# An attention and wavelet block: bias and two evictions moved to ScalarE, bias set-up moved behind the weights, last stores in longer rows

**Profile.** How to read it: one execution, slowest core, us unless ns; L and a number is a source line. 1 busy time by engine, 2 the same in 40 slices (tenths; PEclk the granted TensorE clock), 3 DMA queues, 4 the chain that set the end, 5 groups by cost and what they waited for, 6 DMA issues and landing times.

```text
span 514.8 us, 26265 instructions
## 1 busy us (share of the span) xinstructions
PE 441.1 (86%) x12018; PEld 249.2 (48%) x12018; DVE 417.4 (81%) x680; ACT 291.7 (57%) x432; POOL 123.5 (24%) x198
## 2 busy tenths in 40 slices
PE   0005899999999999899999999999999997899971
PEld 0005355545645536455655555554654664456540
DVE  3899887997989697787999699969996984535983
ACT  0641468638863767248763886467754884365521
POOL 7102000200271009200380018200920074004500
PEclk9999999999999999799999999999999999999996
DMA  7652240353297938884299729893797059713864
GB/s 181 140 114 69 73 115 4 87 129 105 47 174 172 223 82 141 184 211 135 35 184 209 204 54 158 201 216 88 122 208 177 5 91 195 180 40 50 152 135 164
DMA packets 31166, 67.58 MB, mean 131 GB/s; under 512 B 10224, under 2 KB 13648, under 8 KB 31056
## 3 DMA queue, kind: packets, MB, share of 16 engines
q1 hardware_dynamic: 23168, 45.66, 36.6%
q0 software_dynamic: 7168, 19.02, 21.0%
q10 hardware_dynamic: 720, 1.24, 0.7%
HBM read 31.76 MB, written 16.78 MB: 94 GB/s over the span
## 4 chain that ended last, share of the span: by engine, by line
PE 58%; DVE 27%; issue 5%; SPq 4%; ACT 3%; DMA 2%; DVEq 0%; ACTq 0%
PE scores L1153 21%; PE bank L1153 12%; PE scores L1181 6%; DVE inv_sum L1019 5%; DVE bn L750 4%; PE scores L1173 3%; PE group L1196 3%; PE group L1214 3%; PE group L1243 3%; DVE staged L798 3%; PE group L1202 2%; SPq L349 2%; DVE sums L813 2%; PE bank L1108 2%; DVE sums L809 2%
## 5 line engine op out<-in xcount | busy, mean ns | idle before, releaser
L383 POOL DMA_DIRECT2D x_all<-in_x x112 | 88.9, 2878 | 254.8 <-DVE x_all L957 254.8
L1153 PE MATMUL scores<-stack,w_conv 64*32 64x512 f16 x4608 | 134.1, 380 | 1.2 <-issue 0.7
L628 ACT ACTIVATE probs<-scores,t_unit 128x1024 f32<-128x1024 f32 x64 | 71.2, 1113 | 84.9 <-PE scores L1181 84.7
L1153 PEld LDWEIGHTS scores<-stack,w_conv 64*32 64x32 f16 x4608 | 64.4, 92 | 74.9 <-issue 17.9
L1019 DVE RECIPROCAL inv_sum<-group 128x256 f32<-128x256 f32 x32 | 55.8, 1745 | 20.9 <-PE group L1202 20.8
L1181 PE MATMUL scores<-quer,q_unit 32*64 32x256 f32 x1024 | 71.4, 393 | 0.0
L1153 PE MATMUL bank<-stack,w_conv 64*32 64x512 f16 (+1 forms) x2736 | 69.2, 346 | 1.0 <-DVE highs L787 0.9
L1153 PEld LDWEIGHTS bank<-stack,w_conv 64*32 64x32 f16 x2736 | 58.8, 92 | 15.6 <-issue 9.6
L1181 PEld LDWEIGHTS scores<-quer,q_unit 32*64 32x64 f32 x1024 | 33.2, 133 | 36.6 <-issue 28.7
L1196 PE MATMUL group<-probs,values 128*32 128x64 f32 x2048 | 42.8, 224 | 3.6 <-issue 1.9
L1202 PE MATMUL group<-probs,z_ones 128*32 128x128 f32 x1024 | 41.6, 275 | 4.8 <-issue 4.8
(11 more groups left out here) (133 smaller groups left out, 593.3 us busy)
## 6 DMA issues: line engine op xcount, KB each, us to landing
x_all<-in_x SPq DMA_DIRECT2D x128, 128.0 KB, 3.2
out<-x_all SPq DMA_DIRECT2D x120, 128.0 KB, 2.8
x_all<-in_x POOLq DMA_DIRECT2D x112, 128.0 KB, 6.4
stack<-staged SPq DMA_DIRECT2D x72, 132.0 KB, 3.9
stack<-staged POOLq DMA_DIRECT2D x24, 132.0 KB
stack<-staged SPq DMA_DIRECT2D x24, 99.0 KB, 3.7
out<-x_all ACTq DMA_DIRECT2D x8, 128.0 KB, 3.9
stack<-staged SPq DMA_DIRECT2D x24, 33.0 KB, 3.5
```

The source lines that it names most:

```text
L383: pool.dma_start(residual[C * q:C * q + C, at:at + RUN], x_rows[bass.ds(C * img.i, C), of:of + RUN], accum_op=ALU.add).then_inc(added, 16)
L628: nc.scalar.activation(probs[:, u % 2], scores[u % 2][:, :, :, :], ACT.Exp, scale=t_unit[:, :]).then_inc(exped, 1)
L1153: last = nc.tensor.matmul(bank[BANK_OF[name]][C * t:C * t + C, at:at + HW * rows], w_conv[2 * C * half:2 * C * half + 2 * C, split, pair, ...
```

**Timings so far.**

- time, median of 3 runs: 522.42 us (518.76 to 522.53)
- the profiled execution, its own time: 516.89 us
- its span in the profile: 514.8 us
- granted TensorE clock, mean: 0.983
- PE busy: 441.1 us (86%)
- DVE busy: 417.4 us (81%)
- ACT busy: 291.7 us (57%)
- POOL busy: 123.5 us (24%)
- chain that ended last: PE 58%, DVE 27%, issue 5%, SP queue 4%, ACT 3%, DMA 2%
- bias matmuls, 128 of 128x512 f16: 39.5 us busy

**Task.**

```python
# x: (8, 32, 128, 128) float32; per-channel norm first, residual last
x = x + block(group_norm(x))            # 32 groups of one channel

# block(x):
ll, lh, hl, hh = dwt_haar(x)            # four bands of 64 x 64
filt = relu(conv(concat([lh, hl]), w_high1, groups=2, pad=1))
filt = relu(conv(filt, w_high2))
v_inp = depthwise(conv(ll, w_qkv), w_dwconv)[:, 2 * C:]
v = v_inp * filt + v_inp
q = window_partition(roll(ll, (-4, -4)))           # 64 windows of 8 x 8, 4 heads of 8
qn = q / maximum(norm(q), 1e-12)
attn = softmax((einsum(qn, qn) + bias) * temperature)   # the bias is one table for all windows
out = conv(roll(window_reverse(einsum(v, attn)), (4, 4)), w_proj)
yh = relu(conv(concat([lh, hl, hh]), w_highout, groups=3, pad=1))
return idwt_haar(out, *split(yh, 3))
```

**Modification.** Five things are changed. The bias of every unit is spread once to a tile of 128 x 256 in SBUF (one matmul, one copy by ScalarE), and for each of the eight units of an image ScalarE copies it four times side by side into the unit's PSUM tile; the two bias matmuls per unit are left out, and the scores wait for the copy. The copy for unit u + 2 stands in ScalarE's stream right behind the exponential of unit u. The floor under the squared norms (two tiles an image) is taken by ScalarE as a Relu with a bias, and the two hh tiles are taken out of PSUM by ScalarE; VectorE did both. In the set-up, VectorE takes out the weights first, then the statistics of the second image, and then works on the bias; TensorE's wait for the weights comes behind the first squared norms. The last image is stored in rows of 8 KB where two pieces touch, else 4 KB. The diff, with lines left out where code is only moved or small constants are added:

```diff
--- before.py
+++ after.py
@@ -54,10 +54,12 @@
 WC = HW // WS
 HC = WC // 2
 UNITS = 2 * NQ
+PUT_UNITS = (0, 1, 2, 3, 4, 5, 6, 7)
 GROUPS = UNITS // 2
 REL = 2 * WS - 1
...
@@ -359,9 +367,11 @@
 
             eng.wait_ge(merged_last, half + 1)
             for q in (2 * side, 2 * side + 1):
-                for at, of in pieces(q)[2 * half:2 * half + 2]:
-                    eng.dma_start(out_rows[bass.ds(C * LAST.i, C), of:of + RUN],
-                                  x_sb[LAST.place][C * q:C * q + C, at:at + RUN]).then_inc(stored_last[side], 16)
+                first, second = pieces(q)[2 * half:2 * half + 2]
+                whole = second[1] == first[1] + RUN
+                for (at, of), size in (((first, 2 * RUN),) if whole else ((first, RUN), (second, RUN))):
+                    eng.dma_start(out_rows[bass.ds(C * LAST.i, C), of:of + size],
+                                  x_sb[LAST.place][C * q:C * q + C, at:at + size]).then_inc(stored_last[side], 16)
 
         block = ctx.enter_context(nc.Block())
 
...
@@ -528,8 +540,8 @@
             for half in range(2):
                 store_last(sp, half, 0)
             sp.wait_ge(stored, 16 * X_DMAS * (B - 1))
-            sp.wait_ge(stored_last[0], 16 * X_DMAS // 2)
-            sp.wait_ge(stored_last[1], 16 * X_DMAS // 2)
+            sp.wait_ge(stored_last[0], 16 * 4)
+            sp.wait_ge(stored_last[1], 16 * 5)
 
         @block.scalar
         def _(act):
@@ -578,9 +590,13 @@
                 nc.scalar.activation(squares[:, :], low_low[:, :], ACT.Square).then_inc(squared, 1)
 
             def log_norms(img):
+                need(act, q_ready, img.i)
+                for j in range(2):
+                    evict(img, f"ss_{j}", q_temp[:, HALF * j:HALF * j + HALF], ACT.Relu, bias=below[:, :])
                 for j in range(2):
                     wait_evicted(act, img, f"ss_{j}")
-                nc.scalar.activation(q_temp[:, :], q_temp[:, :], ACT.Ln, scale=LOG_LIFT).then_inc(logged, 1)
+                nc.scalar.activation(q_temp[:, :], q_temp[:, :], ACT.Ln, scale=LOG_LIFT,
+                                     bias=lifted[:, :]).then_inc(logged, 1)
 
             def invert_norms(img):
 
...
@@ -628,6 +644,25 @@
                 nc.scalar.activation(probs[:, u % 2], scores[u % 2][:, :, :, :], ACT.Exp,
                                      scale=t_unit[:, :]).then_inc(exped, 1)
 
+            def keep_bias():
+
+                act.wait_ge(bias_spread, 1)
+                nc.scalar.activation(bias_whole[:, :], bank[BANK_OF["v_0"]][:, 0:HEADS * N], ACT.Copy).then_inc(bias_kept, 1)
+
+            def put_bias(img, u):
+
+                act.wait_ge(bias_kept, 1)
+                need(act, exped, UNITS * img.i + u - 1)
+                if u == 0:
+                    for name in ("lh_0", "hl_0"):
+                        wait_evicted(act, img, name)
+                if u == 1:
+                    for name in ("h1_2", "h1_3"):
+                        wait_evicted(act, img, name)
+                nc.scalar.activation(scores[u % 2][:, :, :, :].rearrange("p w h n -> p w (h n)"),
+                                     bias_whole[:, :].unsqueeze(1).broadcast_to([P, HC, HEADS * N]),
+                                     ACT.Copy).then_inc(bias_put, 1)
+
             def place_values(img, j):
 
                 name = f"vt_{j}"
@@ -679,6 +714,8 @@
                 invert_norms(img)
                 need(act, gated, 2 * img.i)
                 value(0)
+                need(act, merge_step, 4 * img.i - 2)
+                high(2, 0)
                 if nxt is not None and prev is not None:
                     norm_ready(nxt)
                     norm_low_low(nxt, 0)
@@ -697,10 +734,13 @@
                     norm_bands(nxt, 0)
                 value(1)
                 filt(0)
+                high(2, 1)
                 if nxt is not None:
                     norm_chunk(nxt, 1)
                 hidden(2)
                 hidden(3)
+                if prev is None:
+                    keep_bias()
                 mask_queries(img)
                 filt(1)
                 need(act, merged, img.i)
@@ -708,17 +748,19 @@
                 high(1, 0)
                 if nxt is not None:
                     norm_chunk(nxt, 2)
-                exp_unit(img, 0)
-                if nxt is not None:
-                    norm_low_low(nxt, 3)
-                exp_unit(img, 1)
-                place_values(img, 1)
-                exp_unit(img, 2)
-                if nxt is not None:
-                    norm_bands(nxt, 3)
-                exp_unit(img, 3)
-                for u in range(4, UNITS):
+                for u in (0, 1):
+                    if u in PUT_UNITS:
+                        put_bias(img, u)
+                for u in range(UNITS):
                     exp_unit(img, u)
+                    if u + 2 in PUT_UNITS:
+                        put_bias(img, u + 2)
+                    if nxt is not None and u == 0:
+                        norm_low_low(nxt, 3)
+                    if u == 1:
+                        place_values(img, 1)
+                    if nxt is not None and u == 2:
+                        norm_bands(nxt, 3)
                 if nxt is not None:
                     square(nxt)
 
@@ -779,10 +821,7 @@
 
                 name = f"{('lh', 'hl', 'hh')[j]}_{half}"
                 b = BANK_OF[name]
-                if j == 2:
-                    need(dve, merge_step, 4 * img.i - 2)
-                else:
-                    need(dve, merged, img.i)
+                need(dve, merged, img.i)
                 wait_tile(dve, img, name)
                 nc.vector.tensor_scalar(highs[:, j, HALF * half:HALF * half + HALF], bank[b],
                                         w_scale[:, 1 + j:2 + j], 0.0, ALU.mult, ALU.max).then_inc(evicted[b], 1)
@@ -816,13 +855,6 @@
                     nc.vector.scalar_tensor_tensor(out=pair[:, :, :, 1, :], in0=pair[:, :, :, 1, :], scalar=2.0,
                                                    in1=pair[:, :, :, 0, :], op0=ALU.mult, op1=ALU.add
                                                    ).then_inc(split, 1)
-
-            def floor_norms(img, j):
-                name = f"ss_{j}"
-                b = BANK_OF[name]
-                wait_tile(dve, img, name)
-                nc.vector.tensor_scalar(q_temp[:, HALF * j:HALF * j + HALF], bank[b],
-                                        (AMP * EPS_NORM) ** 2, None, ALU.max).then_inc(evicted[b], 1)
 
             def make_queries(img):
 
@@ -872,6 +904,25 @@
 
             for c in range(CH):
                 low_parts(FIRST, c)
+            dve.wait_ge(w_turned, 2)
+            turns = w_conv[:, :, :, :, :].rearrange("p s j t o -> p (s j t o)")
+            nc.vector.tensor_copy(turns[:, 0:1024], scores[0][:, :, :, :].rearrange("p a b c -> p (a b c)"))
...
+                                    0.5, None, ALU.mult).then_inc(w_ready, 1)
+            channel_stats(IMAGES[1])
             dve.wait_ge(pads_loaded, 16 * PAD_DMAS)
             raw = bias_raw.rearrange("p y (x h) -> p (y x) h", h=HEADS)
             for h in range(HEADS):
@@ -891,26 +942,7 @@
             for h in range(HEADS):
                 then(nc.vector.tensor_scalar(diag[:, h, :], ident[0:N, 0:N], top[:, h:h + 1], None, ALU.mult))
             assert done[0] == BIAS_STEPS, done[0]
...
-            turned = turned[:, 1024 - 8 * C:]
-            nc.vector.tensor_copy(w_gate[:, :, :].rearrange("p s o -> p (s o)"), turned[:, 0:4 * C])
-            nc.vector.tensor_scalar(w_out[:, :, :].rearrange("p s o -> p (s o)"), turned[:, 4 * C:8 * C],
-                                    0.5, None, ALU.mult).then_inc(w_ready, 1)
             dve.wait_ge(bias_max, 1)
-            dve.wait_ge(cleared, POOL_STEPS)
             then(nc.vector.tensor_tensor(bias, bias, group[0][0:N, :, :, :].rearrange("p s w n -> p (s w n)")[
                 :, 0:HEADS * N].rearrange("p (h n) -> p h n", h=HEADS), ALU.subtract))
             flat_bias = bias.rearrange("p h n -> p (h n)")
...
@@ -927,7 +959,7 @@
 
             def cross_bands(img):
 
-                for name in ("lh_0", "hl_0", "lh_1", "hl_1"):
+                for name in ("hh_1", "lh_0", "hl_0", "lh_1", "hl_1"):
                     wait_evicted(dve, img, name)
                 nc.vector.tensor_tensor(highs[:, 0, :], highs[:, 0, :], highs[:, 2, :], ALU.add
                                         ).then_inc(merge_step, 1)
@@ -1029,23 +1061,19 @@
             def step_image(img, nxt, prev):
                 if nxt is not None and prev is not None:
                     channel_mean(nxt, img)
-                floor_norms(img, 0)
-                floor_norms(img, 1)
                 if prev is None:
-                    channel_stats(nxt)
+                    channel_mean(nxt, img)
                     make_queries(img)
+                    take_variance(img)
                     dwt(nxt, range(0, 1))
-                    channel_mean(nxt, img)
```

(74 more changed lines are left out.)

**Estimate beforehand.** It took TensorE to bound the convolution stage and VectorE the attention stage. 522.4 + 16 for late bands - 7.5 of gains gave about 530 us, set to 528 for stall absorbed by existing waits; range 512 to 538.

**Effect.** Change in run time: +4.3%.

The changed kernel takes 541.83 us (median of 4 runs, 538.97 to 548.2), against 520.68 us for the kernel before in runs beside it (median of 4): a ratio of 1.0429, 95% interval 1.0371 to 1.0488. A run more than 1.5% above the fastest of its kernel stays out of the ratio, here the one of 548.2 us. The profiled execution took 538.97 us.

The account below looks back on a forecast made before the run.

Parts of the forecast that it names:

- VectorE and not TensorE sets the end of the attention stage: Attention stage: removing 4.9 us of bias matmuls an image from TensorE shortens nothing, since VectorE sets the end there.
- The bands come about 3.2 us late and VectorE stalls for 2 us: Fourth scaled bands, behind copies for units 2, 3, 4: end at 267.8, not 264.6 us; seven images lose 2.3 each, +16.
- The cost of a copy: ScalarE, attention stage: one 128x1024 copy, taken from a copy out of SBUF, costs 1.05 us.
- A gain of 4 to 5 us at the start: Set-up: TensorE waited for weights until 54.3 us behind 4 us of bias work on VectorE; 4 to 5 us kept.
- A gain of 2 us in the last image and under 1 us in the stores: Last image: units fall from 2.58 to about 2.25 us, gaining 2 us; fewer last stores gain under 1 us.
- The way to the other side: Next image's work starts earlier, late bands cost nothing, 1.5 us an image won: about 505 us; faster by over 1%, 0.27.
- 7.5 us of gains: Whole kernel: the gains at the start, in the last image and in the last stores, subtracted together from the time.

**Why the kernel became slower, and where the prediction missed.**

The main cause of the 21 us is ScalarE's eight copies of the bias, by two effects. The copies for units 2, 3 and 4 stand ahead of the scaling of the next image's wavelet bands (the fourth and last chunk of them), which VectorE needs next and the fills of the next convolutions wait for: with these three copies alone the kernel took 530.1 us, 2.5% over the kernel before (about 12 us), and with the other five alone 514.2 us, 0.6% under it. And the copies delay the exponentials of the first units, so that TensorE waits and then runs at its lower clock: with all eight copies, and the waits filled with matmuls that nothing reads, the kernel took 527.0 us instead of 541.8, a ratio of 1.015 instead of 1.043 (about 14 us; 2.4 us of the gain in the profiled execution lie ahead of the first filled wait, which leaves an estimate of 12). Without any copy it took 517.9 us, a ratio of 1.000. The two effects sum to some 24 us, and the five harmless copies give back 3 of them (0.6%); each of these figures has an interval of 3 to 5 us to either side.

**VectorE and not TensorE sets the end of the attention stage: right.** The prediction said that taking the bias matmuls off TensorE shortens nothing there. The kernel without 40 us of matmuls has images of 57 us at the full clock where those without gaps took 54, and with five copies, the bands on time and still 25 us of bias matmuls gone, the first six take 53.7 to 56.2 us. Only where the clock fell was TensorE the limit.

**The bands come about 3.2 us late and VectorE stalls for 2 us: right in kind, a little too large in sum.** The bands end 12.1 us after the convolutions instead of 9.0, the stall is 1.67 us. The prediction gave 16 us for this over seven images; the runs give 11 to 13 (three copies against none: 530.1 against 517.9 us; eight copies with the waits filled against five copies: ratios 1.015 against 0.994). Moving only the bands ahead of the copies took an image at the full clock from 57.1 to 55.0 us, 2.1 us where the prediction had 2.3. The cost of a copy, put at 1.05 us, measured 1.03; the instruction from which it was taken is a Square within SBUF and not a copy, and it made no difference. The Trainium skill, in ScalarE: Activation LUTs, section What ACT_TABLE_LOAD costs, gives an instruction with immediate operands 186 ns plus 0.833 ns per element, by which 1024 elements would be 1.04 us, an estimate from that page; the trace agrees with 1.03.

**What the prediction left out: TensorE's clock, 12 to 14 us.** This is the step that failed most. It took TensorE to be idle at no cost, since VectorE sets the end. In three of seven images the granted clock went from 1.00 to 0.50 after waits of 0.4 to 1.3 us for ScalarE, in two of the three with an issue gap of about 1.2 us behind them, and stayed low for the rest of the attention stage (a fourth image had a short fall, 0.97 in its mean); a unit's score matmuls took 1.98 us instead of 1.09, and TensorE became what set the end. These images took 59.3 to 62.3 us against 57.1 to 57.4.

Moving the bands ahead of the copies shows the two effects apart: images at the full clock went down to 55.0 us, but TensorE waited up to 1.8 us in one piece, the clock fell in five of seven images of the profiled execution, and the kernel took 533.9 to 553.4 us. The Trainium skill, in TensorE: Matmul & The Clock Gate, section HAM oscillation, tells of a kernel that pays for the lower clock anew after each wait between bursts of matmuls, and advises an order that keeps the array fed. The traces agree in part: 0.50 after the waits of the first units, and 0.97 or more with the waits filled; but not after each such row of waits.

What tips the clock was not settled. In the changed kernel itself one image fell behind waits of 0.47, 0.87 and 1.32 us and another kept the clock of 1.00 with waits of 0.46, 0.87, 1.32 and 0.90 us. With the copies for units 2, 3 and 4 alone TensorE waited for the exponentials nearly as long (16.8 against 18.5 us in all), and its mean clock stayed at 0.97 to 0.98; there the other five units still had their bias matmuls. The kernel before had one such fall too, in an image of 58.2 us at a mean clock of 0.94, behind an issue gap of 2.3 us.

**A gain of 4 to 5 us at the start: wrong; it became a loss of 2.8 us.** The weights were ready earlier and the first convolutions began at 54.1 us instead of 57.7, but their first 288 matmuls took 9.78 us instead of 8.13, at a clock that fell to 0.50 in them, and a new wait came in that the prediction had not priced: the spread bias sits in a bank that a convolution needs, and ScalarE empties it late in its order. TensorE waited 3.51 us and then lost 1.6 us more to the lower clock. The gain of 3.5 us less these 6.8 is -3.3, near the -2.8 measured. With that copy moved up in ScalarE's order, in the kernel with five copies, the first transposes begin at 85.2 us, 1.4 earlier than in the kernel before, and the whole takes 511.4 us instead of 514.2. Even then the gain is a third of what was forecast; the first 288 matmuls took 10.60 us there.

**A gain of 2 us in the last image and under 1 us in the stores: did not arrive in the sum.** The last stage took 39.1 us (38.9 before). Units did fall from 2.58 to 2.15 us, but two issue gaps of 2.07 and 0.83 us took it back in the profiled execution. With no copies at all the stage took 37.9 us, with five 37.8: the gain of 1 us there is not the copies', and which of the other parts gives it no run shows.

**The way to the other side: wrong as put, but not empty.** VectorE's relief alone gives nothing (1.000 without copies, where TensorE has its bias matmuls back), and both together gave 0.6% with five copies. What it needed was bands on time, an undisturbed clock and no wait for the spread bias: with five copies and the spread bias taken early the kernel is faster by 1.6% (0.9840, 0.9769 to 0.9911).

So the forecast direction held, slower by the late bands, and the forecast 528 us did not: the loss had a second cause that it did not price, and 7.5 us of gains were subtracted of which none arrived in the changed kernel.

**What to carry to other kernels.**

When work is moved to an engine with idle time, look at what stands behind it in that engine's order: a copy of 1 us is free behind the last deadline of a stage and costs the stage where three of them stand ahead of an operand that the limiting engine reads. Before matmuls are taken off TensorE, ask what it will do instead: if it will wait in pieces, price the units at the lower clock as well. And a buffer that is borrowed once, as the bank of the spread bias, is held until the borrower's turn in the emptying engine's stream, not until the data is there.

**What the runs showed of the hardware that was not expected.**

Matmuls whose result nothing reads, placed in TensorE's waits, made the kernel 2.7% faster (527.0 against 541.8 us), with a granted clock of 0.97 to 0.98 against 0.91 to 0.93. In the three images of the changed kernel where it fell for long, the clock stayed at 0.50 for 17 to 20 us, to the end of the attention stage and the start of the next convolutions, while the records show TensorE busy in all of it (4.00 of 4 us in the windows). Waits of the same lengths, in other images of the same execution, left it at 1.00.

The trace also has gaps on TensorE of 0.8 to 2.3 us that no wait explains, inside rows of small matmuls, in both kernels (2.29 us before one bias matmul of the kernel before, 2.07 us in the last image after). Their places differ from kernel to kernel, and two of the three falls of the clock in the attention stages after came right behind one. What they are no run here shows.
